# A Trainium2 kernel of mixed convolution and expert stages: TensorE's order of work in the first expert stage, with a pair's three down projections in one go and both combining products together

## The chip, the cores and the metric

The kernel runs on one core of a Trainium2 chip. The metric is device time in microseconds: median of 3 runs 613.82 us (611.83 to 615.04).

## The reference, cut to what matters

The program is a chain of eight stages on an image of 4 x 64 x 16 x 16 (1024 tokens of 64 channels): four pairs of a convolution-like mixer and a token mixer, each added to its input. The change lies in the second stage, the first expert stage:

```python
logits = flat @ router_w.T
probs = softmax(logits)
topk_probs, topk_idx = top_k(probs, 2)                 # of 8 experts
topk_probs = topk_probs / (sum(topk_probs) + 1e-09)
gates = einsum('nk,nke->ne', topk_probs, one_hot(topk_idx))
h1 = einsum('nc,ehc->neh', flat, w1)                   # 682 hidden
h3 = einsum('nc,ehc->neh', flat, w3)
h = silu(h1) * h3
y = einsum('neh,ech->nec', h, w2)
out = einsum('ne,nec->nc', gates, y)
```

## The kernel before, in words

Every stage is a block in which each engine has its own program, tied together by semaphores, and ends with a barrier of all engines (`retire`). `l0_ffn_stage` (line 584) computes the chosen experts alone. The 2 x 1024 pairs of token and expert are sorted by expert into blocks of 128 slots: 8 blocks, one for each expert, and 15 spare ones, 23 in all, in three chunks of 8. Two blocks are worked at a time, as a pair q (0 to 11), one in the upper and one in the lower half of TensorE's array; pair 11 has one block. The hidden dimension has 6 tiles of 114 (the last 112), and a unit r = 3q + u (0 to 35) is a pair with two of these tiles.

What stands in TensorE's program, in the order of a token's way:

- `dispatch(c)` (line 686) gathers a chunk's tokens with products with a 0/1 selection matrix (hot, float16), into bank 7 of PSUM; `tag(c)` and `turn_tag(c)` (lines 704 and 720) gather each slot's gate and token number the same way, into bank 7 too.
- `up(r)` (line 727): h1 and h3 of the unit's two hidden tiles, 16 products of 64 rows each, in two banks of four by turns, so that it waits until unit r - 2 is read. `down(r)` (line 749): the product with w2, 8 products of 64 columns each, added up in bank 6 over a pair's three units.
- `turn(q)` (line 764): one transpose of the pair's result, into bank 7.
- `combine(q, i)` (line 775): block i's result is added to the tokens, 2 products of 512 columns in float32r, in banks 0 and 1, by the 0/1 matrix `back`.

The other engines follow in the order of units. ScalarE: silu of h1 (line 846), in units 0 to 14 a distance tile for the selection matrices (line 828), and in units with u = 1 the copy of bank 6 of the pair before (ysb, line 860). VectorE: the product with h3 (hid, line 995), in units 0 to 15 a selection tile (hot, line 939), and in units with u = 2 from unit 5 on the weighing of the pair before, `weigh(q)` (line 976), three operations (yg, a cast and a subtraction for the two halves of yhl, lines 985 to 987), which read bank 7 and raise the semaphore y. `dispatch`, `tag`, `turn` and `combine` wait for y. GpSimd makes `back` for each block (line 670) in four buffers, so that block n waits until block n - 4 is combined. SyncE loads the spare blocks' weights into a ring of five pairs; a load waits for the last down of the pair whose place it takes (line 638).

The order of TensorE's work is written out by hand (lines 786 to 809): up(r), down(r - 2), turn at every third unit, and the two combines of a pair at the starts of the two units behind that, each by itself:

```python
if r >= 8 and r % 3 != 1:
    combine((r - 8) // 3, (r - 8) % 3)
up(r)
...
if r >= 2:
    down(r - 2)
if r >= 5 and r % 3 == 2:
    turn((r - 5) // 3)
```

Of the kernel before, what the change touches and what calls it, by code (L numbers as in the profile page):

```python
# [545 lines left out]
PAIRS0 = CHUNKS * E0 // 2  # L546
UNITS = 3 * PAIRS0
# [36 lines left out]
def l0_ffn_stage(nc, m, w, ew):  # L584
# [5 lines left out]
    with ExitStack() as ctx:  # L590
# [82 lines left out]
        def _(t):  # L673
# [12 lines left out]
            def dispatch(c):  # L686

                if c:
                    t.wait_ge(S("y"), 3 * c - 1)
                else:  # L690
                    t.wait_ge(S("xh"), 2)
                n_th = 0
                for j in range(NB):
                    t.wait_ge(S("hot"), NB * c + j + 1)
                    for x in [hot[:, c % 2, j]] + ([other[:, j // 2]] if two(c, j) else []):
                        for z in range(2):
                            for h in range(2):
                                n = width(c, h)
                                last = t.matmul(m.PS[h * C:(h + 1) * C, 7, 0:n], xh[:, z, j, :], x[:, h * HALF:h * HALF + n],
                                                start=(n_th == 0), stop=(j == NB - 1 and z == 1), skip_group_check=True, tile_position=(0, h * C))  # L700
                            n_th += 1
                last.then_inc(S("dispatch"), 1)

            def tag(c):

                t.wait_ge(S("tags"), 1)
                t.wait_ge(S("xs"), c + 1)
                if c:
                    t.wait_ge(S("y"), 3 * c)
                n_th = 0  # L710
                for j in range(NB):
                    for x in [hot[:, c % 2, j]] + ([other[:, j // 2]] if two(c, j) else []):
                        for k in range(4):
                            n = min(2 * P, BLOCKS * P - c * CHUNK - k * 2 * P)
                            last = t.matmul(m.PS[32 * k:32 * (k + 1), 7, 0:n], tags[:, j, :], x[:, 2 * P * k:2 * P * k + n],
                                            start=(n_th == 0), stop=(j == NB - 1), skip_group_check=True, tile_position=(0, 32 * k))
                        n_th += 1
                last.then_inc(S("tag"), 1)

            def turn_tag(c):  # L720

                t.wait_ge(S("tagged"), c + 1)
                for i in range(2):
                    last = t.transpose(m.PS[:, 7, (2 + i) * P:(3 + i) * P], tagged[:, i * P:(i + 1) * P], m.ident[:])
                last.then_inc(S("tag_turned"), 1)

            def up(r):
                q, u = divmod(r, 3)
                c = q // 4
                if r >= 2:  # L730
                    t.wait_ge(S("hid"), r - 1)
                if u == 0:
                    if q % 4 == 0:
                        t.wait_ge(S("xs"), c + 1)
                    if q == 0:
                        t.wait_ge(m.sem("early_w13"), 16 * 2 * E0)
                    if q >= 4:
                        t.wait_ge(S(f"wr{(q - 4) % RINGW}"), 16 * ring_dmas(q))
                for z in range(2):
                    for k in (2 * u, 2 * u + 1):  # L740
                        a, n = HT[k]
                        for i in range(len(blocks(q))):
                            rows = slice(i * C, (i + 1) * C)
                            lhsT = ew.w13[rows, q, z, a:a + n] if q < 4 else wr[rows, (q - 4) % RINGW, z, a:a + n]
                            last = t.matmul(m.PS[0:n, unit_bank(r) + i, (2 * z + k % 2) * P:(2 * z + k % 2 + 1) * P], lhsT,  # L745
                                            xs[rows, c, q % 4 * P:(q % 4 + 1) * P], start=True, stop=True, tile_position=(i * C, 0))
                last.then_inc(S("up"), 1)

            def down(r):
                q, u = divmod(r, 3)  # L750
                if r == 0:
                    t.wait_ge(m.sem("early_w2"), 16 * 2 * E0)
                if u == 0 and q >= 1:
                    t.wait_ge(S("ysb"), q)
                t.wait_ge(S("hid"), r + 1)
                for k in (2 * u, 2 * u + 1):
                    n = HT[k][1]
                    for i in range(len(blocks(q))):
                        lhsT = ew.w2[0:n, q + i * E0 // 2, k, :] if q < 4 else w2r[0:n, (q - 4) % RINGW, i, k, :]
                        last = t.matmul(m.PS[i * C:(i + 1) * C, 6, q % 2 * P:(q % 2 + 1) * P], lhsT, hid[0:n, q % 2, i, k, :],  # L760
                                        start=(k == 0), stop=(k == NJ - 1), skip_group_check=True, tile_position=(0, i * C))
                last.then_inc(S("down"), 1)

            def turn(q):
                rows = C * len(blocks(q))
                if q >= 1:
                    t.wait_ge(S("y"), q)
                if q in (0, 3, 6):
                    t.wait_ge(S("token"), q // 3 + 1)
                if q in (2, 5):  # L770
                    t.wait_ge(S("xs"), q // 3 + 2)
                t.wait_ge(S("ysb"), q + 1)
                t.transpose(m.PS[:, 7, 0:rows], ysb[0:rows, q % 2, :], m.ident[0:rows, 0:rows]).then_inc(S("turned"), 1)

            def combine(q, i):
                if i >= len(blocks(q)):
                    return
                n = turn_of[blocks(q)[i]]
                t.wait_ge(S("y"), q + 1)
                t.wait_ge(S("back"), n + 1)  # L780
                for h in range(2):
                    last = t.matmul(m.PS[:, h, :], yhl[:, q % 2, i, :], back[:, n % 4, h * HALF:(h + 1) * HALF],
                                    start=(n == 0), stop=(n == BLOCKS - 1), skip_group_check=True)
                last.then_inc(S("combine"), 1)
# [1 line left out]
            keep_warm(t, m, 5, 14)  # L786
            dispatch(0)
            for r in range(UNITS):
                if r >= 8 and r % 3 != 1:
                    combine((r - 8) // 3, (r - 8) % 3)  # L790
                up(r)
                if r in (10, 19):
                    dispatch(r // 9)
                if r in (2, 12, 21):
                    tag(r // 10)
                if r in (3, 13, 22):
                    turn_tag(r // 10)
                if r >= 2:
                    down(r - 2)
                if r >= 5 and r % 3 == 2:  # L800
                    turn((r - 5) // 3)
            down(UNITS - 2)
            down(UNITS - 1)
            combine(PAIRS0 - 3, 1)
            turn(PAIRS0 - 1)
            combine(PAIRS0 - 2, 0)
            combine(PAIRS0 - 2, 1)
            combine(PAIRS0 - 1, 0)
            t.wait_ge(S("acc"), 1)
            t.wait_ge(m.sem("y_ready"), m.backs + 1)  # L810
# [2214 lines left out]
```

## Time and profile before

| What | us |
|---|---|
| Median of 3 runs | 613.82 |
| The profiled execution | 616.36 |
| Its span, first to last instruction | 613.6 |
| TensorE busy in the span | 496.5 |
| VectorE busy | 411.4 |
| ScalarE busy | 240.4 |
| GpSimd busy | 158.2 |
| TensorE busy from 94 to 184 us | 86.01 |

The profile is of one execution. Times in a timeline are from the span's start. A line of a timeline may stand for several instructions ("x16"), and its duration then reaches from the first one's start to the last one's end. A matmul's end is modelled: products overlap, so the distance from start to start is the better measure of what a group costs. Brackets show the idle time ahead of an instruction and what ended it; "issue" means that nothing in the profile ended it. PEld is the loading of weights, which can overlap PE's products.

### The profile page before, as it was taken

What the parts mean: (1) busy time and instruction counts of PE and PEld (TensorE: products, weight loads), DVE (VectorE), ACT (ScalarE), POOL (GpSimd) and SP (SyncE); (2) the same over time, 40 slices, a digit from 0 to 9 for tenths busy, and PEclk for the clock granted to TensorE, in tenths of its full rate; (3) what the DMA queues carried; (4) which work ended last, traced back from release to release, by engine and by line L of the source; (5) the groups of instructions that cost most, each with busy time, mean ns of one, the idle gap of its engine ahead of it and who ended that gap; (6) DMA issues with size and microseconds to landing.
All of it is one profiled execution on the core that took longest, in us unless ns stands there. A gap on an engine that the chain in (4) does not pass through costs nothing. (4 is left out here: it accounts for less than half of the span.)

```text
span 613.6 us, 9578 instructions
## 1 busy us (share of the span) xinstructions
PE 496.5 (81%) x3410; PEld 324.6 (53%) x3410; DVE 411.4 (67%) x1192; ACT 240.4 (39%) x370; POOL 158.2 (26%) x150
## 2 busy tenths in 40 slices
PE   5748788999997799698899677769987879969931
PEld 4648776766776684576443444543455443335410
DVE  2593476674554663569893588587456969878966
ACT  2200447652322841182443788145712424520011
POOL 2000101986883000300100598161001050520000
PEclk9555889999997999789899887979998899989875
DMA  2820003534102500410400000030002010000000
GB/s 77 187 52 0 1 2 106 155 98 125 38 1 65 79 1 0 152 42 2 108 0 1 1 2 2 23 83 1 1 1 81 2 47 2 2 2 0 1 1 17
DMA packets 21680, 23.88 MB, mean 39 GB/s; under 512 B 11348, under 2 KB 16451, under 8 KB 21248
## 3 DMA queue, kind: packets, MB, share of 16 engines
q1 hardware_dynamic: 21632, 23.26, 14.5%
q8 instruction: 27, 0.44, 0.3%
q14 instruction: 21, 0.17, 0.1%
HBM read 19.74 MB, written 0.26 MB: 33 GB/s over the span
## 5 line engine op out<-in xcount | busy, mean ns | idle before, releaser
L670 POOL TENSOR_SCALAR l0f_back<-l0w_iota,l0f_token 128x1024 fp32r<-128x1024 f16 x23 | 65.7, 2871 | 44.1 <-DVE l0f_token L974 34.5
L208 PE MATMUL PS<-ident 128*128 128x128 f32 x420 | 63.4, 321 | 14.0 <-PEq L86 5.2
L208 PEld LDWEIGHTS PS<-ident 128*128 128x128 f32 x420 | 60.6, 233 | 16.6 <-issue 16.2
L1510 POOL TENSOR_TENSOR l2c_den<-l2c_far,l2c_den 128x1024 f32<-128x1024 f32 x16 | 37.3, 2371 | 51.3 <-ACT l2c_den L1669 51.3
L995 DVE TENSOR_TENSOR l0f_hid<-l0f_silu,PS 114x512 f32<-114x512 f32 (+1 forms) x36 | 23.8, 662 | 33.3 <-ACT l0f_silu L846 33.1
L2583 DVE SCALAR_TENSOR_TENSOR l3g_ring<-l3g_rows,l3g_ad,l_countT 128x1024 f32<-128x1024 f32 (+1 forms) x36 | 39.0, 1161 | 6.6 <-PE PS L2796 6.0
L846 ACT ACTIVATE l0f_silu<-PS 114x512 f32<-114x512 f32 (+1 forms) x36 | 20.8, 579 | 37.5 <-PE PS L745 36.2
L1519 PE MATMUL PS<-l2c_xp,l2c_wqkv 128*128 128x512 f32 x72 | 33.5, 619 | 1.3 <-ACT l2c_xp L130 1.3
L745 PE MATMUL PS<-l0f_xs,l0f_wr 64*114 64x128 f32 (+1 forms) x360 | 27.2, 281 | 0.0
L1098 PE MATMUL PS<-l1c_vrow,l1c_pos_w 112*128 112x256 f32 x112 | 25.4, 386 | 1.4 <-issue 1.4
L745 PEld LDWEIGHTS PS<-l0f_xs,l0f_wr 64*114 64x114 f32 (+1 forms) x360 | 22.3, 174 | 7.2 <-issue 6.1
L1519 PEld LDWEIGHTS PS<-l2c_xp,l2c_wqkv 128*128 128x128 f32 x72 | 14.1, 197 | 19.4 <-issue 17.9
L1098 PEld LDWEIGHTS PS<-l1c_vrow,l1c_pos_w 112*128 112x128 f32 x112 | 21.0, 189 | 6.1 <-issue 2.4
L1752 DVE TENSOR_TENSOR l2c_att<-l2c_wgt,PS 128x1024 f32<-128x1024 f32 x16 | 19.0, 1218 | 6.8 <-ACT l2c_wgt L1675 3.9
L828 ACT ACTIVATE l0f_dist<-l0w_iota,l0f_minus_mid 128x1024 f16<-128x1024 f16 (+1 forms) x20 | 21.7, 1097 | 4.4 <-DVE l0f_minus_mid L921 4.4
L1921 ACT ACTIVATE l2f_hid<-PS,l2f_b 128x512 f32<-128x512 f32 x32 | 20.3, 681 | 6.8 <-PE PS L1857 6.4
L2690 PE MATMUL PS<-l3g_hot_s,l3g_hot_t 128*128 128x512 f16 x96 | 22.0, 379 | 0.7 <-DVE l3g_hot_s L2486 0.7
L2486 DVE TENSOR_SCALAR l3g_hot_s<-l3g_iota,l3k_place 128x1024 f16<-128x1024 f16 x48 | 19.9, 481 | 0.0
L1857 PE MATMUL PS<-l2f_xs,l2f_hi 128*128 128x512 f32 x32 | 15.7, 491 | 4.6 <-ACT l2f_hid L1921 2.4
L1669 ACT ACTIVATE l2c_den<-PS,l2c_smooth 128x1024 f32<-128x1024 f32 x16 | 17.6, 1101 | 4.1 <-PE PS L1573 4.1
L2796 PE MATMUL PS<-l3g_ring,l3g_V 128*32 128x512 f32 x128 | 18.0, 681 | 1.1 <-DVE l3g_ring L2583 1.1
L1675 ACT ACTIVATE l2c_wgt<-l2c_den 128x1024 f32<-128x1024 f32 x16 | 16.8, 1056 | 4.6 <-POOL l2c_den L1510 4.2
(650 smaller groups left out, 1093.0 us busy)
## 6 DMA issues: line engine op xcount, KB each, us to landing
l0f_wr<-in_l_w SPq DMA_DIRECT2D x30, 170.5 KB
l0w_w<-in_l_w SPq DMA_DIRECT2D x16, 170.5 KB, 4.9
l0f_w2r<-l0w_w SPq DMA_DIRECT2D x15, 171.0 KB
l3k_edge<-in_edges SPq DMA_DIRECT2D x2, 1024.0 KB
l2c_wqkv<-in_l_wqkv SPq DMA_DIRECT2D x3, 384.0 KB
l0w_w<-in_l_w SPq DMA_DIRECT2D x8, 142.5 KB
l2f_raw<-in_l_w SPq DMA_DIRECT2D x2, 512.0 KB, 6.3
l1c_pos_w<-in_l_pos_w SPq DMA_DIRECT2D x1, 784.0 KB, 5.2
```

The lines of the kernel that those rows point to most:

```text
L208: t.matmul(m.PS[:, bank, 0:P], m.ident[:], m.ident[:], start=True, stop=True)
L670: g.tensor_scalar(back[:, n % 4, :], ew.iota[:], token[:, c, k, at:at + 1], None, ALU.is_equal).then_inc(S("back"), 1)
L745: last = t.matmul(m.PS[0:n, unit_bank(r) + i, (2 * z + k % 2) * P:(2 * z + k % 2 + 1) * P], lhsT, xs[rows, c, q % 4 * P:(q % 4 + 1) * P], ...
L828: a.activation(dist[:, i % 4, 0:n], ew.iota[:, 0:n], ACT.Abs, bias=minus_mid[:, c, j:j + 1]).then_inc(S("dist"), 1)
L846: a.activation(silu[0:HP, r % 2, 0:n, :], m.PS[0:HP, unit_bank(r):unit_bank(r) + n, 0:2 * P], ACT.Silu).then_inc(S("silu"), 1)
L995: v.tensor_tensor(hid[0:HP, q % 2, 0:n, 2 * u:2 * u + 2, :].rearrange("p i k f -> p i (k f)"), silu[0:HP, r % 2, 0:n, :], m.PS[0:HP, unit_ ...
L1098: last = t.matmul(m.PS[:, 4 + c, (b % 2) * N:(b % 2 + 1) * N], pos_w[:, dx, g, :], vrow[:, b, :, dx:dx + WW], start=(dx == 0), stop=(dx == ...
L1510: g_.tensor_tensor(den[:, u % R], heads(far, u), den[:, u % R], ALU.subtract).then_inc(S("exponent"), 1)
L1519: last = t.matmul(m.PS[:, bank, :], wqkv[:, j, z, :], xp[:, 2 * h:2 * h + 2, dy:dy + HH, dx:dx + WW], start=(j == 0), stop=(j == len(PAIRS ...
L1921: a.activation(hid[:, q % R, :], m.PS[:, 2 + q % 3, :], ACT.Relu, bias=b1[:, e, j:j + 1]).then_inc(S("hid"), 1)
L2583: v.scalar_tensor_tensor(out=buffer(b, h)[:, part], in0=rows[:, h, part], scalar=ad[:, b, h:h + 1], in1=countT[:, b, part], op0=ALU.is_lt, ...
L2690: last = t.matmul(seg_bank(s, h), hot_t[:, s % 2, j, :], hot_s[:, s % 2, j, h * HALF:(h + 1) * HALF], start=False, stop=(j == SLOT - 1), * ...
```

## The change

In the loop over units TensorE does a pair's three downs together in the middle unit of the next pair, where the third of them stood before, and both combines of a pair together behind the turn of the next pair. In the tail behind the loop the two combines of pair 10 stand ahead of the last turn, and those of pair 9 have moved into the loop. The other engines' programs are as they were. The name of the change also speaks of a contiguous histogram of edges; the diff has nothing of that.

```diff
@@ -786,8 +786,7 @@
             keep_warm(t, m, 5, 14)
             dispatch(0)
             for r in range(UNITS):
-                if r >= 8 and r % 3 != 1:
-                    combine((r - 8) // 3, (r - 8) % 3)
+                q, u = divmod(r, 3)
                 up(r)
                 if r in (10, 19):
                     dispatch(r // 9)
@@ -795,16 +794,19 @@
                     tag(r // 10)
                 if r in (3, 13, 22):
                     turn_tag(r // 10)
-                if r >= 2:
-                    down(r - 2)
-                if r >= 5 and r % 3 == 2:
-                    turn((r - 5) // 3)
-            down(UNITS - 2)
-            down(UNITS - 1)
-            combine(PAIRS0 - 3, 1)
-            turn(PAIRS0 - 1)
+                if q >= 1 and u == 1:
+                    for x in range(3 * (q - 1), 3 * q):
+                        down(x)
+                if q >= 1 and u == 2:
+                    turn(q - 1)
+                if q >= 2 and u == 2:
+                    combine(q - 2, 0)
+                    combine(q - 2, 1)
+            for x in range(UNITS - 3, UNITS):
+                down(x)
             combine(PAIRS0 - 2, 0)
             combine(PAIRS0 - 2, 1)
+            turn(PAIRS0 - 1)
             combine(PAIRS0 - 1, 0)
             t.wait_ge(S("acc"), 1)
             t.wait_ge(m.sem("y_ready"), m.backs + 1)
```

## Rows read from the trace of the kernel before

**Rows 1.** The page: busy time of TensorE, and DMA over 40 slices.

```profile
PE 496.5 (81%) x3410; PEld 324.6 (53%) x3410; DVE 411.4 (67%) x1192; ACT 240.4 (39%) x370; POOL 158.2 (26%) x150
...
DMA  2820003534102500410400000030002010000000
```

**Rows 2.** Windows: busy us (instructions) of each engine, clock, DMA share, GB/s.

```profile
94.00:184.00 90.00, 86.01 (x1065) 63.59 (x1066) 54.94 (x109) 42.93 (x71) 65.74 (x23) 1.00 0.31 89
...
184.00:195.00 11.00, 8.90 (x49) 8.07 (x49) 4.92 (x23) 2.08 (x3) 2.23 (x4) 0.69 0.12 31
```

**Rows 3.** Waits from 94 to 190 us: total us, times, longest.

```profile
ACT l0f_silu L846 <- PE PS L745: 36.2, 29, 1.8
...
DVE l0f_hid L995 <- ACT l0f_silu L846: 33.1, 23, 5.0
...
PEld PS L745 <- issue: 7.9, 28, 0.4
```

**Rows 4.** Timeline of PE, one period of three units: start, us, what.

```profile
154.10 1.13 PE L745 MATMUL PS<-l0f_xs,l0f_wr 64*114 64x128 f32 x16
155.16 0.66 PE L760 MATMUL PS<-l0f_hid,l0f_w2r 114*64 114x128 f32 x8
155.75 0.33 PE L773 MATMUL PS<-ident,l0f_ysb 128*128 128x128 f32 x1
155.84 0.71 PE L782 MATMUL PS<-l0f_back,l0f_yhl 128*128 128x512 f32 x2
156.48 1.13 PE L745 MATMUL PS<-l0f_xs,l0f_wr 64*114 64x128 f32 x16
...
159.78 0.74 PE L782 MATMUL PS<-l0f_back,l0f_yhl 128*128 128x512 f32 x2
160.44 1.13 PE L745 MATMUL PS<-l0f_xs,l0f_wr 64*114 64x128 f32 x16
```

**Rows 5.** Timeline of PE: groups in one go (two ups, two downs, three combines).

```profile
94.53 2.00 PE L745 MATMUL PS<-l0f_xs,l0w_w 64*114 64x128 f32 x32 [0.69 <-ACT l0f_xs L832]
...
181.36 1.09 PE L760 MATMUL PS<-l0f_hid,l0f_w2r 114*64 114x128 f32 x8
...
183.24 1.68 PE L782 MATMUL PS<-l0f_back,l0f_yhl 128*128 128x512 f32 x6
```

**Rows 6.** Timeline of DVE behind the up at 154.10.

```profile
155.97 0.69 DVE L995 TENSOR_TENSOR l0f_hid<-l0f_silu,PS 114x512 f32<-114x512 f32 x1 [1.21 <-ACT l0f_silu L846]
...
157.30 1.12 DVE L987 TENSOR_TENSOR l0f_yhl<-l0f_yg,l0f_yhl 128x128 fp32r<-128x128 f32 x1
158.35 0.69 DVE L995 TENSOR_TENSOR l0f_hid<-l0f_silu,PS 114x512 f32<-114x512 f32 x1
```

**Rows 7.** Timeline of DVE in units 14 to 16.

```profile
131.14 0.69 DVE L995 TENSOR_TENSOR l0f_hid<-l0f_silu,PS 114x512 f32<-114x512 f32 x1 [0.85 <-ACT l0f_silu L846]
...
132.43 0.88 DVE L986 CAST l0f_yhl<-l0f_yg 128x128 fp32r<-128x128 f32 x1
...
134.98 1.31 DVE L939 TENSOR_SCALAR l0f_hot<-l0f_dist,l0f_half_gap 128x896 f16<-128x896 f16 x1
136.22 0.67 DVE L995 TENSOR_TENSOR l0f_hid<-l0f_silu,PS 114x512 f32<-114x512 f32 x1
```

**Rows 8.** Timeline of PE at a dispatch, and at the last tag.

```profile
116.27 3.64 PE L699 MATMUL PS<-l0f_hot,l0f_xh 128*64 128x512 f16 x32
...
145.39 1.13 PE L745 MATMUL PS<-l0f_xs,l0f_wr 64*114 64x128 f32 x16
...
149.85 1.05 PE L715 MATMUL PS<-l0f_hot,l0f_tags 128*32 128x256 f16 x32 [0.95 <-DVE l0f_yhl L987]
```

**Rows 9.** Timeline of POOL, one of four like it.

```profile
160.68 5.66 POOL L670 TENSOR_SCALAR l0f_back<-l0w_iota,l0f_token 128x1024 fp32r<-128x1024 f16 x2 [0.68 <-PE PS L782]
```

**Rows 10.** Timeline of PE and DVE in the tail: the last turn, the last weighing.

```profile
183.04 0.27 PE L773 MATMUL PS<-ident,l0f_ysb 64*128 64x64 f32 x1
...
183.91 0.23 DVE L987 TENSOR_TENSOR l0f_yhl<-l0f_yg,l0f_yhl 128x64 fp32r<-128x64 f32 x1
```

## The prediction

> **What bounds the kernel now.** I read the page first. TensorE (PE) is busy for 81% of the span [rows 1], but that is a mean over many stages and says nothing of this change, which touches one of them. So the windows came next: the first expert stage's loop lies at 94 to 184 us of the span. There PE is busy for 86.0 of 90 us at a granted clock of 1.00 (2.4 GHz), VectorE (DVE) for 54.9, ScalarE (ACT) for 42.9, GpSimd (POOL) for 65.7 [rows 2]. The list of waits says the same from the other side: ACT waits for PE 29 times and 36.2 us, DVE for ACT's result behind it 33.1 us, and PE's weight loads stand 28 times behind "issue", 7.9 us in all, which is idle time without a releaser [rows 3]. PE is the bound of the loop, so a reordering pays by what it takes from PE's own queue, and costs by the waits it opens.
>
> The timeline of PE shows what there is to take. One period of three units runs from 154.10 to 160.44 us, 6.34 us: up, down, turn, combine, up, down, up, down, combine, and again [rows 4]. From the start of one group to the next an up (8 pairs of products) takes 1.06 us, a down (4 pairs) 0.59, a combine (2 products) 0.64 to 0.66. The same groups in a run are cheaper [rows 5]: two ups in one go take 2.00 us of busy time against 1.13 for one, so the second costs 0.87; the second of two downs costs 1.09 - 0.66 = 0.43; each further combine (1.68 - 0.73) / 2 = 0.47. So each boundary between unlike groups costs PE 0.16 to 0.19 us. It is not the wait instruction ahead of each group that costs this: the downs at 181.36 have one between them, and the turn at 155.75 is followed by a combine after 0.09 us although that too has waits, but uses the array in the same full form.
>
> **The change, part by part.** PE alone is reordered; no product, no copy and no transfer is added or taken away.
>
> Downs. Before, a pair's three downs stand behind three ups; now they stand together behind the middle up of the next pair, where the last of them stood already. Neighbouring downs rise from 1 to 24: 23 x 0.16 = 3.7 us less.
>
> Ups. With the downs gone, the ups of units 3q and 3q+1 touch. Units 12 and 21 have a tag behind them and unit 3 a tag's turn, so pairs 1, 4 and 7 are out; with units 1 and 2 that makes 10 neighbours against 2 before: 8 x 0.19 = 1.5 us less.
>
> Combines. Both products of a pair come after the next turn: 11 neighbours against 2 before, 9 x 0.18 = 1.6 us less. Gross gain: 6.8 us, and a period of 6.34 - 2 x 0.16 - 0.19 - 0.18 = 5.65 us.
>
> Now the waits, each from the chain that leads to it.
>
> *The next up.* An up waits for the product with the gate two units back (hid), since they share a bank. In the row of the steady part hid starts 1.87 us after its up's start (154.10 to 155.97) and takes 0.69; the three operations of the weighing follow and end 4.32 us after the up's start; only then comes the next hid, ending at 4.94 [rows 6]. In the new order the up that needs that hid starts 5.65 us after the first one: slack of about 0.6, no wait. The up two units behind the first starts at 1.06 + 0.08 + 1.11 + 0.97 = 3.22 us and needs a hid that ends at 2.56: no wait. In the first 16 units DVE also makes a selection tile (hot) per unit, up to 1.31 us each, and the cast in the weighing may take 0.88 us; from 131.14 to 136.89 it worked three units' hids, two such tiles and a weighing without a gap, 5.75 us, which is more than the 5.65 that PE now needs for three units [rows 7]. The bounds are 0 us (DVE makes its backlog good in time) and 2 us in all (0.5 in each of the four pairs concerned). A walk through the first 17 units by these durations gives waits of 0.3, 0.3 and 0.5 us at the ups of units 7, 8 and 17: I take 1.1 us.
>
> *Bank 7.* The two later dispatches and tags write the bank that the weighing reads. That is free about 4.46 us after the start of the up with which the turn goes (145.39 to 149.85) [rows 8]. Before a dispatch PE had 5.1 us of work in that time (up, down, turn, combine, up, down, up), and the row at 116.27 shows no wait; now it has 1.06 + 0.08 + 1.11 (a turn, 0.64 + 0.47 for two combines) + 1.93 (two ups) = 4.18. That makes 0.3 us each, or 0.8 where a selection tile is in DVE's way too: I take 0.55, twice 1.1. Before a tag PE had 3.44 us and waited 0.95 at the last one; it now has 3.31, so 0.15 more each, 0.3 us.
>
> *POOL.* Its two combining tiles (back) take 5.66 us and start when a first combine of a pair is done; at present it idles 0.68 us per pair [rows 9]. In the new order both periods are equal, POOL is busy without a break. Four buffers cover that: a tile begun 0.9 us after combine (q,0) is done 6.6 us after it at the latest and read 11.3 us after it. Cost nothing; without this cover it would be the new bound at 5.7 us, which is hardly worse.
>
> *The queue of SyncE.* Its loads wait for the last down of a pair, which stays in its place. The DMA row falls to 1 and 0 tenths in the slices from 153 us [rows 1], while the last pair's weights are used three periods behind 156.48 us, at some 171 us in the new order: nothing.
>
> *The tail.* Before, the last turn (183.04) is followed by four combining products, under which DVE weighs the last block (to 184.14) [rows 10, 5]. Now they stand ahead of the turn and nothing is left to cover the 1.24 us from turn to the last combine: 0.95 us more than before. Two of them also need the weighing before, which POOL, by then busy without a break, slows as in the steady rows (its last operation 1.12 us, at the end 0.23) [rows 6, 10]: 0.25 us. Together 1.2 us (bounds 0.9 and 1.9).
>
> Sum: -6.8 + 1.1 + 1.1 + 0.3 + 1.2 = -3.1 us. The stages behind start at a barrier and shift as they are. The profiled execution took 616.36 us (613.6 of span and 2.8 around it) and stands 2.5 us above the median of the runs, 613.82, so the sum reads 613.3 for such an execution and 610.7 for the median. The bounds of the terms (ups 0 to 2, dispatches 0.6 to 1.6, tags 0.3, tail 0.9 to 1.9) give 1.0 to 5.0 us gained.
>
> **The rivals.** *Full gain.* The waits at the ups and dispatches don't come, because DVE's backlog of selection tiles is made good in the gaps; only the tail loses. -6.8 + 1.2 + 0.3 = -5.3: 608.5 us. For it: hid waits for ACT 33.1 us in this loop [rows 3], so DVE has gaps. Against it: those 5.75 us without one.
>
> *DVE and ACT become the bound.* The weighing and the selection tiles set the pace in the first half and the weighing under a busy POOL in the second; each of some ten pairs loses 0.36 us instead of three losing 1.1 together. -3.1 - 1.1 + 3.6 = -0.6: 613.2 us. The rows speak for it up to unit 16 and against it after that, with 0.6 us of slack. The Trainium skill has a rule that would make this the outcome: TensorEngine Tiling (Array Packing), Performance Considerations, says that tiling speeds up TensorE but not the emptying of PSUM, which may become the bottleneck. By that rule the gain would end where the copies out of PSUM are full, and by the rows that holds for one part of the loop only.
>
> *Slower than before.* One mechanism could turn the sign: the weighing stretches while POOL works without a break. It stands ahead of the hid that the third next up waits for. It takes 1.76 us now (156.66, where hid ends, to 158.42) [rows 6], and half a microsecond more with the cast at 0.88 [rows 7]. The slack ends at 2.4; to lose the whole gain and 3.1 us more over ten pairs takes 0.62 us per pair beyond that, a weighing of 3.0 us. Then 616.9 us. No row shows such a one.
>
> *It does not save its boundaries.* Were the 0.16 us tied to a group's first wait and not to the form, nothing would be gained and the tail lost: 615.0 us. The two places named above speak against it.
>
> **How the numbers follow.** 0.5% of this kernel, 3.1 us, is about what a measurement can tell from no change, and the forecast lies on that line. Forecast 0.62 (half of it beyond the line), full gain 0.15, DVE and ACT as the bound 0.16, slower 0.04, boundaries not saved 0.03. Faster by over 0.5%: 0.31 + 0.15 = 0.46, rounded up to 0.47; slower: 0.06 with the part of the last case that measures so; same: 0.47. The range goes from 608.3 (full gain and a little) to 613.6 (the second rival).
>
> **What would show it.** Right: 24 downs adjoin, the period from unit 23 on is 5.65 us, the third up of a pair waits nothing, dispatches wait 0.3 to 0.8 us, tags 1.1, POOL has no idle time from 160 to 175 us, the last combine starts 1.24 us after the last turn, the stage ends 3 us sooner. Wrong: a period over 5.9 with PE waiting for hid (second rival, or the slower one), or one of 6.3 with no waits (boundaries not saved).

## The result, and the profile after

The changed kernel takes 607.49 us (median of 15 runs, 604.58 to 614.83), the kernel before in the same set 613.83 us; the ratio is 0.9893, with a 95% interval of 0.9864 to 0.9922. That is 6.6 us less (4.8 to 8.3). Ratios leave out executions in a slower state: here the one at 614.83 us, and in e11_pad23 below one of twelve, at 1582.43 us. The direction of the forecast holds, its size does not: 3.1 us were forecast and the range ended at 608.3.

The loop can be read apart from the rest. From the start of the first up to the start of the last combine it took 89.75 us before (94.53 to 184.28) and 84.56 after (95.34 to 179.90): 5.2 us. The forecast for this stretch was 3.1.

PE's timeline of one period in the changed kernel, which answers to [rows 4]:

```profile
151.33 1.13 PE L745 MATMUL PS<-l0f_xs,l0f_wr 64*114 64x128 f32 x16
152.39 0.33 PE L773 MATMUL PS<-ident,l0f_ysb 128*128 128x128 f32 x1
152.48 1.18 PE L782 MATMUL PS<-l0f_back,l0f_yhl 128*128 128x512 f32 x4
153.58 2.01 PE L745 MATMUL PS<-l0f_xs,l0f_wr 64*114 64x128 f32 x32
155.52 1.53 PE L760 MATMUL PS<-l0f_hid,l0f_w2r 114*64 114x128 f32 x24
156.98 1.13 PE L745 MATMUL PS<-l0f_xs,l0f_wr 64*114 64x128 f32 x16
```

Three units now take five groups of PE's work and 5.65 us (151.33 to 156.98), as forecast, against nine groups and 6.34. The further downs cost 0.44 each (1.53 for 24 products against 0.66 for 8), the further combine 0.46.

PE's timeline at the places where the forecast had put waits, in order of time: the up of unit 7, dispatch, tag, dispatch, tag.

```profile
108.44 1.13 PE L745 MATMUL PS<-l0f_xs,l0w_w 64*114 64x128 f32 x16 [0.46 <-DVE l0f_hid L997]
...
115.84 3.64 PE L699 MATMUL PS<-l0f_hot,l0f_xh 128*64 128x512 f16 x32 [0.46 <-DVE l0f_yhl L989]
...
125.14 1.06 PE L715 MATMUL PS<-l0f_hot,l0f_tags 128*32 128x256 f16 x32 [1.03 <-DVE l0f_yhl L989]
...
138.88 3.42 PE L699 MATMUL PS<-l0f_hot,l0f_xh 128*64 128x512 f16 x31
...
147.45 1.05 PE L715 MATMUL PS<-l0f_hot,l0f_tags 128*32 128x256 f16 x32 [0.30 <-DVE l0f_yhl L989]
```

The first dispatch and tag wait as forecast (0.46 and 1.03 us). The second dispatch waits nothing where 0.55 was forecast, and the second tag 0.30 where it waited 0.95 before [rows 8] and 1.1 was forecast. Why these two came out shorter can be read from DVE's timeline of the same period as above, to be held against [rows 6]:

```profile
153.20 0.69 DVE L997 TENSOR_TENSOR l0f_hid<-l0f_silu,PS 114x512 f32<-114x512 f32 x1 [1.42 <-ACT l0f_silu L848]
153.80 0.28 DVE L987 TENSOR_TENSOR l0f_yg<-PS,l0f_slot_gate 128x128 f32<-128x128 f32 x1
154.12 0.42 DVE L988 CAST l0f_yhl<-l0f_yg 128x128 fp32r<-128x128 f32 x1
154.58 0.29 DVE L989 TENSOR_TENSOR l0f_yhl<-l0f_yg,l0f_yhl 128x128 fp32r<-128x128 f32 x1
155.45 0.69 DVE L997 TENSOR_TENSOR l0f_hid<-l0f_silu,PS 114x512 f32<-114x512 f32 x1 [0.58 <-ACT l0f_silu L848]
```

The subtraction (the last line but one) takes 0.29 us, where it took 1.12. The weighing ends 3.54 us after its up's start (151.33 to 154.87), where it ended after 4.32, and DVE then idles 0.58 us where it had gone on at once. GpSimd is busy in one stretch for this part, against pairs with gaps of 0.68 in [rows 9]:

```profile
153.36 25.44 POOL L670 TENSOR_SCALAR l0f_back<-l0w_iota,l0f_token 128x1024 fp32r<-128x1024 f16 x9 [1.91 <-PE PS L782]
```

The tail, PE's timeline (with [rows 10] and the last row of [rows 5]):

```profile
176.18 1.53 PE L760 MATMUL PS<-l0f_hid,l0f_w2r 114*64 114x128 f32 x12
177.63 1.19 PE L782 MATMUL PS<-l0f_back,l0f_yhl 128*128 128x512 f32 x4
178.76 0.27 PE L773 MATMUL PS<-ident,l0f_ysb 64*128 64x64 f32 x1
179.90 0.73 PE L782 MATMUL PS<-l0f_back,l0f_yhl 128*128 128x512 f32 x2 [0.88 <-DVE l0f_yhl L989]
```

The combines of pair 10 follow the downs at once, and the last one starts 1.14 us after the last turn with 0.88 us of waiting: the exposed weighing of the forecast.

### The profile page after: what moved, and what is told of

Read it like the earlier page. It is cut to its first block and busy times, and to the rows that moved or that the text cites. A ratio compares the mean times of both kernels' runs of the same rounds, so it can differ in the third digit from the quotient of the medians.

```text
span 605.3 us, 9578 instructions
## 1 busy us (share of the span) xinstructions
PE 488.6 (81%) x3410; PEld 323.6 (53%) x3410; DVE 406.1 (67%) x1192; ACT 240.3 (40%) x370; POOL 158.4 (26%) x150
## 5 line engine op out<-in xcount | busy, mean ns | idle before, releaser
L1521 PE MATMUL PS<-l2c_xp,l2c_wqkv 128*128 128x512 f32 x72 | 31.8, 593 | 1.2 <-ACT l2c_xp L130 1.2
L745 PE MATMUL PS<-l0f_xs,l0f_wr 64*114 64x128 f32 (+1 forms) x360 | 25.6, 278 | 0.0
L1242 DVE TENSOR_TENSOR l1c_prod<-l1c_proj,l1c_lam 128x512 f32<-128x512 f32 x16 | 9.9, 686 | 12.8 <-ACT l1c_lam L1182 12.8
```

The source lines that it names most:

```text
L1521: last = t.matmul(m.PS[:, bank, :], wqkv[:, j, z, :], xp[:, 2 * h:2 * h + 2, dy:dy + HH, dx:dx + WW], start=(j == 0), stop=(j == len(PAIRS ...
```

## The experiments

Loop times (first up to last combine) come from each kernel's one profile. The kernels before and after were profiled twice each and their loops agree within 0.02 us, so this measure tells 0.1 us apart, where the program's time tells 2 us.

| Kernel | Loop, us | to before | Program, ratio to before |
|---|---|---|---|
| before, and once more | 89.75, 89.74 | | |
| after, and once more | 84.56, 84.54 | -5.19 | 0.9893 (0.9864 to 0.9922) |
| e1_downs | 87.50 | -2.25 | 0.9947 (0.9929 to 0.9966) |
| e2_combines | 88.32 | -1.43 | 0.9977 (0.9937 to 1.0016) |
| e3_tail | 83.83 | -5.92 | 0.9900 (0.9866 to 0.9934) |
| e4_fill_full | 95.74 | +5.99 | single run |
| e5_fill_same | 86.50 | -3.25 | single run |
| e6_pool_late | 91.94 | +2.19 | single run |
| e7_sub_more | 90.20 | +0.45 | 1.0065 (1.0033 to 1.0096) |
| e8_best | 84.41 | -5.34 | 0.9890 (0.9845 to 0.9934) |
| e10_pad | 94.39 | +4.64 | 1.0051 (1.0016 to 1.0085) |
| e11_pad23 | 89.69 | -0.06 | 1.0012 (0.9978 to 1.0046) |

**The two halves of the change.** The downs alone:

```diff
-                if r >= 2:
-                    down(r - 2)
+                if r >= 4 and r % 3 == 1:
+                    for x in range(r - 4, r - 1):
+                        down(x)
...
-            down(UNITS - 2)
-            down(UNITS - 1)
+            for x in range(UNITS - 3, UNITS):
+                down(x)
```

> The kernel before with the three downs of a pair together and the combines where they were. Boundary theory (each boundary between unlike groups costs PE 0.16 to 0.19 us): 23 new down neighbours and, as nothing stands between them any more, 8 new up neighbours, 3.7 + 1.5 us, less about 1.2 us of new waits ahead of dispatch and tags (PE has 3.9 and 3.1 us of work where bank 7 is free after 4.5): the stage from its first up to the addition to X ends 4.0 us sooner than before. Rival (the gain of the change lies in later stages, by their clock): the stage gains no more than 1 us and the program time moves as it likes.

The combines alone (and the tail of the change):

```diff
-                if r >= 8 and r % 3 != 1:
-                    combine((r - 8) // 3, (r - 8) % 3)
...
+                if r >= 8 and r % 3 == 2:
+                    combine((r - 8) // 3, 0)
+                    combine((r - 8) // 3, 1)
...
-            combine(PAIRS0 - 3, 1)
-            turn(PAIRS0 - 1)
             combine(PAIRS0 - 2, 0)
             combine(PAIRS0 - 2, 1)
+            turn(PAIRS0 - 1)
```

> The kernel before with only the two combines of a pair together behind the turn, and the tail of the change. Boundary theory: 9 new neighbours x 0.18 = 1.6 us, tags wait 0.45 us less each because 3.9 us of work stand ahead of them in place of 3.44, the tail loses 0.95 us: the stage is 1.5 us shorter, which with the downs' part makes up the change's 5.2. Rival (the downs alone do it): nothing or a loss of the tail's 1 us.

The combines gave 1.43 us, as expected. The downs gave 2.25 where 4.0 were expected, and together the halves make 3.7 of the change's 5.2. In e1_downs PE waits more than in either kernel, at the second dispatch and the second tag (PE's timeline), and the subtraction is the long one of before (DVE's timeline of the period behind them):

```profile
139.44 3.42 PE L699 MATMUL PS<-l0f_hot,l0f_xh 128*64 128x512 f16 x31 [0.62 <-DVE l0f_yhl L988]
...
149.45 1.05 PE L715 MATMUL PS<-l0f_hot,l0f_tags 128*32 128x256 f16 x32 [1.54 <-DVE l0f_yhl L988]
```

```profile
157.18 1.12 DVE L988 TENSOR_TENSOR l0f_yhl<-l0f_yg,l0f_yhl 128x128 fp32r<-128x128 f32 x1
```

The two later tags of e1_downs wait 2.47 us together, against 1.51 before, and its two later dispatches 1.10 against nothing: 2.1 us more, where 1.2 were expected. The up of unit 7 waits 0.47. In e2_combines all subtractions take 0.29 us, but now the cast ahead of them is the long one:

```profile
155.69 1.02 DVE L986 CAST l0f_yhl<-l0f_yg 128x128 fp32r<-128x128 f32 x1
```

In the steady part the three operations of the weighing take 1.84 us together before and in e1_downs, 1.66 in e2_combines and 1.07 in the changed kernel, from the start of the first to the end of the last. So neither half shortens the weighing much by itself, and only both together bring it to 1.07. With the downs alone, boundaries go out of PE's queue and PE comes to wait for the weighing instead.

**What a boundary costs.** In the changed kernel, one product with 32 moving columns was put between a pair's downs, once in the form of the full array, once in the form of the downs. Both fillers go to a free part of the downs' bank and disturb the downs' sums there; all of the kernel's own work is still done.

```diff
                     for x in range(3 * (q - 1), 3 * q):
                         down(x)
+                        if x < 3 * q - 1:
+                            t.matmul(m.PS[:, 6, 256:288], m.ident[:], m.ident[:, 0:32], ...)
```

```diff
+                            t.matmul(m.PS[0:C, 6, 256:288], m.ident[0:HP, 0:C], m.ident[0:HP, 0:32], ..., tile_position=(0, 0))
```

> The changed kernel with one product of the full array form (128 rows, 128 columns, 32 moving columns, to a free part of bank 6) between a pair's downs, 24 in all; with e5_fill_same it measures a boundary by itself. Form theory (a change of the array's form costs it): a filler costs its own 0.03 to 0.1 us and two boundaries, 0.3 us, a run of three downs takes some 0.7 us more than without, and the loop from first up to last combine some 8 us more. Rival (the cost hangs on a group's first wait): it costs no more than the filler of e5_fill_same.

> As e4_fill_full, but the filler has the form of the downs around it (114 rows, 64 columns at the first column tile, 32 moving columns). Form theory: it costs its own 0.03 to 0.1 us, a run of three downs takes 0.1 to 0.2 us more than without, the loop 1 to 2.5 us. Rival: as much as e4_fill_full.

PE's timeline of a run of three downs in e4_fill_full:

```profile
154.42 0.66 PE L760 MATMUL PS<-l0f_hid,l0f_w2r 114*64 114x128 f32 x8
155.00 0.41 PE L801 MATMUL PS<-ident 128*128 128x32 f32 x2
155.34 0.66 PE L760 MATMUL PS<-l0f_hid,l0f_w2r 114*64 114x128 f32 x8
155.93 0.41 PE L801 MATMUL PS<-ident 128*128 128x32 f32 x2
156.27 0.66 PE L760 MATMUL PS<-l0f_hid,l0f_w2r 114*64 114x128 f32 x8
156.86 1.13 PE L745 MATMUL PS<-l0f_xs,l0f_wr 64*114 64x128 f32 x16
```

It takes 2.44 us (154.42 to 156.86), against 1.46 without fillers (155.52 to 156.98 above): 0.49 per filler. In e5_fill_same the same run takes 1.69 us (150.71 to 152.40), 0.115 per filler:

```profile
150.71 0.66 PE L760 MATMUL PS<-l0f_hid,l0f_w2r 114*64 114x128 f32 x8
...
152.40 1.13 PE L745 MATMUL PS<-l0f_xs,l0f_wr 64*114 64x128 f32 x16
```

A filler with two changes of form costs 0.375 us more, 0.19 a change, at the upper end of the forecast's 0.16 to 0.19. The filler in full form also loads 128 weight columns in place of 64, and what that costs is part of the 0.375, so that this is an upper bound for the change of form. Both fillers cost more than expected: the run of three downs grew by 0.98 us where 0.7 were expected and by 0.23 where 0.1 to 0.2 were, and the loop by 11.2 us over the changed kernel's where 8 were expected (e5_fill_same: 1.9, within its 1 to 2.5). A second price, free of the weight columns, stands in the kernel before, where the first turn is followed by an up, and most others by a combine, which has the turn's own form:

```profile
106.95 0.33 PE L773 MATMUL PS<-ident,l0f_ysb 128*128 128x128 f32 x1
107.21 1.13 PE L745 MATMUL PS<-l0f_xs,l0w_w 64*114 64x128 f32 x16
```

From turn to up it is 0.26 us, from turn to combine 0.09 [rows 4]: 0.17 for the change. The form theory holds, not the one of the first wait.

**The phase of GpSimd's tiles.** In the kernel before, an even block's tile was made to wait for one combine more:

```diff
-                    g.wait_ge(S("combine"), n - 3)
+                    g.wait_ge(S("combine"), n - 3 + (n % 2 == 0))
```

> The kernel before, in which GpSimd's tile for an even block waits for one more combine, so that its two tiles of a pair start 2.4 us later in a period; TensorE's order and the weighing are as before. Phase theory (a cast or subtraction of VectorE that starts in the first 1.2 us of a GpSimd tile is held to its end): the subtraction, 1.12 us before at 0.14 us behind a tile's start, takes 0.29, and the cast takes longer instead, if it starts behind the tile's start; the loop is within 0.5 us of before, since nothing waits for it. Rival (the order of TensorE's products, by reads or writes of PSUM, makes the subtraction long): it stays at 1.12 us.

DVE's and GpSimd's timelines:

```profile
157.07 0.69 DVE L995 TENSOR_TENSOR l0f_hid<-l0f_silu,PS 114x512 f32<-114x512 f32 x1 [1.21 <-ACT l0f_silu L846]
157.67 0.28 DVE L985 TENSOR_TENSOR l0f_yg<-PS,l0f_slot_gate 128x128 f32<-128x128 f32 x1
157.99 1.01 DVE L986 CAST l0f_yhl<-l0f_yg 128x128 fp32r<-128x128 f32 x1
159.04 0.29 DVE L987 TENSOR_TENSOR l0f_yhl<-l0f_yg,l0f_yhl 128x128 fp32r<-128x128 f32 x1
```

```profile
157.81 5.66 POOL L670 TENSOR_SCALAR l0f_back<-l0w_iota,l0f_token 128x1024 fp32r<-128x1024 f16 x2 [2.87 <-PE PS L782]
```

TensorE's order is that of before, and the subtraction takes 0.29 us. Now the cast, which starts 0.18 us behind the tile's start, is held to 1.19 us behind it. The phase theory holds for these operations. The weighing as a whole is only 0.18 us shorter (1.66 for 1.84), so this run moves the long operation and does not show what a short weighing is worth; the next one does. The loop grew by 2.19 us where 0.5 was allowed. For 1.83 of them I had missed the reason: the last tile comes late as well, and the last combine waits for it.

**A longer weighing in the changed kernel.** The subtraction was done four times with the same values.

```diff
...
+                for _ in range(3):
+                    do(v.tensor_tensor(yhl[:, q % 2, 0:n, C:2 * C], yg[:, q % 2, 0:n, :], yhl[:, q % 2, 0:n, 0:C], ALU.subtract))
```

> The changed kernel with the last operation of the weighing done four times (same values), so that the weighing is some 0.8 us longer, about what the forecast had assumed by taking 1.12 us for that operation. If the waits of PE hang on the weighing's length: dispatches and tags wait 0.5 to 0.9 us more each, the last combine 0.8, ups in the first 17 units some 0.5 in all; the stage is 3 to 5 us longer than with the change, and the ups of the steady part wait nothing (slack 0.6 us). If DVE has room everywhere: under 1 us longer.

The loop is 5.64 us longer than with the change, above the 3 to 5 expected. PE's timeline in the tail:

```profile
180.55 1.20 PE L782 MATMUL PS<-l0f_back,l0f_yhl 128*128 128x512 f32 x4 [0.81 <-DVE l0f_yhl L991]
181.68 0.27 PE L773 MATMUL PS<-ident,l0f_ysb 64*128 64x64 f32 x1
183.60 1.22 PE L782 MATMUL PS<-l0f_back,l0f_yhl 128*128 128x512 f32 x2 [1.65 <-DVE l0f_yhl L991]
```

The waits that grew are those at the dispatches (0.46 to 1.05, 0 to 0.33), the tags (1.03 to 1.92, 0.30 to 1.28), the up of unit 8 (by 0.9) and the two combines of the tail (0 to 0.81, 0.88 to 1.65): 5.3 us. The period of the steady part stayed at 5.65 us, without a wait, with a weighing of 1.96 us there, counted as in the prediction from the end of hid (0.98 with the change, 1.76 before). So the weighing's length is worth more than five times itself in this loop, and not at the ups of the steady part but at the readers of bank 7 and in the tail.

The kernel as a whole is slower than before (1.0065), by 4.0 us (2.0 to 5.9), but only 0.45 us of that lie in the loop. In its one profile 2.25 us more lie directly behind it: from the last combine to the addition to X it took 5.73 us against 3.48, at a mean granted clock of 0.50 against 1.00. The 16 products there, in e7_sub_more and in before:

```profile
185.65 3.65 PE L815 MATMUL PS<-l0f_fold,l0f_acc 128*128 128x64 f32 x16 [0.83 <-ACT l0f_acc L868]
```

```profile
185.75 1.97 PE L813 MATMUL PS<-l0f_fold,l0f_acc 128*128 128x64 f32 x16 [0.83 <-ACT l0f_acc L866]
```

PE had waited 0.81 and 1.65 us in the tail just before. Whether these waits brought the clock down was not tested: e5_fill_same, with 0.88 us of wait ahead of its last combine like the changed kernel, took 5.25 us there at 0.65, the changed kernel 3.57 and 3.63 at 1.00 and 0.96.

**Versions of the tail and of the places before bank 7.** With the combine of pair 9, the last turn and the two combines of pair 10 in the order of before:

```diff
                     combine(q - 2, 0)
-                    combine(q - 2, 1)
+                    if r < UNITS - 1:
+                        combine(q - 2, 1)
...
+            combine(PAIRS0 - 3, 1)
+            turn(PAIRS0 - 1)
             combine(PAIRS0 - 2, 0)
             combine(PAIRS0 - 2, 1)
-            turn(PAIRS0 - 1)
```

> The changed kernel with the tail of the kernel before: one combine of pair 9 behind the last downs, the last turn, then the two of pair 10, which cover the last weighing. Tail theory: the wait of 0.88 us ahead of the last combine goes, stage 0.8 us shorter than the change, 6.0 shorter than before. Rival (GpSimd, busy without a break, is the bound of the tail, and its last tile comes later): the last combine waits for back instead, and the stage is as long as with the change.

```profile
175.03 0.73 PE L782 MATMUL PS<-l0f_back,l0f_yhl 128*128 128x512 f32 x2
175.69 0.27 PE L773 MATMUL PS<-ident,l0f_ysb 64*128 64x64 f32 x1
175.89 1.86 PE L782 MATMUL PS<-l0f_back,l0f_yhl 128*128 128x512 f32 x6
```

Six combining products follow the turn in 1.86 us, against 1.68 in [rows 5], so nearly without a wait; the loop is 0.73 us shorter than the change's (0.8 expected) and the shortest of all, 5.9 us under before. Then the downs were put ahead of the dispatches and tags, on top of that:

```diff
+                early = {10: 2, 19: 5, 12: 3, 21: 6}.get(r)
+                if early is not None:
+                    for x in range(3 * early, 3 * early + 3):
+                        down(x)
                 if r in (10, 19):
                     dispatch(r // 9)
...
-                if q >= 1 and u == 1:
+                if q >= 1 and u == 1 and r not in (10, 13, 19, 22):
```

> The changed kernel with the tail of e3_tail, and the three downs of units 10, 13, 19 and 22 ahead of the dispatches and tags (of units 10, 12, 19, 21) instead of behind them, so that they cover the weighing. Wait theory: the waits of 0.46 (dispatch), 1.03 and 0.30 us (tags) go, and 0.73 us in the tail as e3_tail measured: the loop is 2.5 us shorter than with the change, 7.7 shorter than before, ratio to before 0.987. Rival (VectorE's own chain, which starts later behind a later dispatch, gives it back at the next ups): the loop is no shorter than with e3_tail.

```profile
122.55 1.06 PE L715 MATMUL PS<-l0f_hot,l0f_tags 128*32 128x256 f16 x32
...
127.47 0.30 PE L773 MATMUL PS<-ident,l0f_ysb 128*128 128x128 f32 x1 [1.37 <-DVE l0f_token L982]
```

The tag no longer waits, but the next turn does, 1.37 us for token, and the turn behind the last tag stands 0.89 us, there without a releaser in the profile. The token comes out of the tag, and a later tag makes it late. The loop is 0.6 us longer than e3_tail's. The expectation of 2.5 us failed; the rival had the sign right and the wrong wait.

**What lies behind the loop.** The two profiles of before and after differ by 8.3 us in span, 5.2 of it in the loop. To see whether the rest belongs to the change, the loop of the changed kernel was filled up to the length of before.

```diff
             combine(PAIRS0 - 2, 1)
+            keep_warm(t, m, 5, 44)
             turn(PAIRS0 - 1)
```

> The changed kernel with 44 filler products (0.12 us each, 5.2 us) ahead of the last turn, so that the loop is as long as before and all that comes behind it starts when it did. If the change's gain is the loop's 5.2 us and nothing else: ratio to before 0.997 to 1.003. If a further gain lies in later stages whatever their start: 0.994 to 0.996.

A filler product turned out to take 0.226 us, so that 9.9 us were added instead of 5.2. The loop is 4.64 us longer than before and the program 3.1 us (1.0 to 5.2), in accord with the loop, but not the test meant. With 23 products in place of 44:

> The changed kernel with 23 filler products (0.226 us each, 5.2 us) ahead of the last turn: the loop is as long as before. If the change's gain is the loop's 5.2 us and what lies behind it scatters by itself: ratio to before 0.997 to 1.003. If later stages gain too whatever their start: 0.994 to 0.996.

The loop is back at 89.69 us and the ratio at 1.0012 (0.9978 to 1.0046): with its 5.2 us given back, no gain of the change is seen, though the interval would still hold one of 1.3 us. Last, each kernel once more:

> The kernel before once more, for its profile: its stage from the third to the fourth addition to X (the last expert stage but one) took 63.7 us in the one profile and 60.1 in the changed kernel's. If these 3.6 us are a matter of the granted clock in a single execution, this profile may show either; if they belong to the kernel before, 63.7 again. The loop takes 89.7 to 89.8 us.

> The changed kernel once more, for its profile: loop 84.5 to 84.6 us; its second to last expert stage either 60.1 or 63.7 us by the clock it is granted, or 60.1 again if that belongs to the change.

The windows from the third to the fourth addition to X, in before, in before once more, in after and in after once more (the third number from the end is the granted clock):

```profile
394.43:458.15 63.72, 54.99 (x286) 29.63 (x287) 42.31 (x152) 29.32 (x47) 12.68 (x24) 0.89 0.11 26
```

```profile
393.70:453.83 60.13, 51.57 (x286) 27.82 (x287) 42.36 (x152) 29.49 (x47) 12.66 (x24) 0.94 0.12 28
```

```profile
389.33:449.43 60.10, 51.68 (x286) 27.91 (x287) 42.24 (x152) 29.55 (x47) 13.07 (x24) 0.94 0.12 28
```

```profile
389.49:453.20 63.71, 54.98 (x286) 29.64 (x287) 42.32 (x152) 29.31 (x47) 12.74 (x24) 0.89 0.11 26
```

Either kernel takes either time, 60.1 us at a mean clock of 0.94 and 63.7 at 0.89. The 3.6 us by which the first two profiles differed here are an execution's own.

## Why the prediction was right or wrong

**Right.** PE bounds the loop; a boundary between unlike groups costs 0.16 to 0.19 us and goes with the form, not with the wait (e4_fill_full, e5_fill_same); the gross gain, 6.8 us forecast, to which the 5.2 measured and the 1.4 of waits below add up within 0.2; a period of 5.65 us; no wait at the third up, also with a weighing of 1.96 us; SyncE and GpSimd no bound, GpSimd busy without a break; the place of the tail's loss.

**Wrong: the sum of the waits**, 3.7 us forecast. By place, as measured: ups 0.6 (0.46 at unit 7 and 0.14 at unit 8, none at unit 17) for 1.1; dispatches 0.46 for 1.1; tags 1.33 together against 1.51 before, so 0.2 less, for 0.3 more (the last one fell from 0.95 to 0.30, the first grew from 0.56 to 1.03, as it had not waited 0.95 before); tail 0.85 (the 0.95 forecast less 0.1, since the last combine came 1.14 us behind the turn and not 1.24, and nothing at the combines of pair 10) for 1.2; and the wait of 0.3 us that a down had for ysb before went away, which I had left out. That makes 1.4 us, and 6.8 - 1.4 = 5.4, against 5.2 measured.

**The step that failed** lies behind most of what was forecast too much: the 0.5 at unit 17 (the weighing three units ahead of it takes 0.87 us where it took 2.35), the 0.55 at the second dispatch, 0.8 at the last tag and 0.25 in the tail. *Bank 7*, *The next up* and *The tail* took the weighing's end from the rows of before, 4.32 to 4.46 us after its up, as a fixed property of DVE's chain. It was a property of the old rhythm. In the kernel before a first combine starts GpSimd's tile 0.9 us behind it, and the second tile then starts just ahead of the subtraction, which is held for 0.83 us. I had noted that a cast may take 0.88 us and a subtraction 1.12 or 0.23, and read that as the slowness of DVE beside a busy GpSimd. But the trace of before also had short ones beside a busy GpSimd: the subtractions of the first three pairs, at 109.43, 115.36 and 124.58 us, of the same size and with GpSimd at work without a break from 105.20 to 128.38.

```profile
124.58 0.29 DVE L987 TENSOR_TENSOR l0f_yhl<-l0f_yg,l0f_yhl 128x128 fp32r<-128x128 f32 x1
```

From my reading I concluded that a GpSimd without a break would make it worse. It is not the load that decides but where in the tile the operation starts, and the change moves that. e6_pool_late shows it without a touch to PE. e1_downs, which keeps the old rhythm, keeps the subtraction at 1.12 us from its fifth weighing on, and gains 2.25 us only.

A second error went the other way and hid part of the first. e7_sub_more has a weighing 0.2 us longer than I had assumed (its last one 0.8), and its waits come to 7.0 us (5.64 and the change's 1.4), not 3.7. An estimate for the assumed length, by 5.8 us of loop for each of weighing (5.64 over 0.98), is 7.0 - 5.8 x 0.2 - 0.8 = 5.0. So even for the length that it assumed the forecast had priced the waits too low; in e7_sub_more the tags wait 3.20 us together, for 2.2 forecast, and the combines of pair 10 wait 0.81, for 0.25. That the forecast missed by 2.1 us and not by more owes something to luck.

**The rivals.** What happened is the first one, full gain (-5.3 in the loop), with a reason other than the one it was given; it had 0.15. DVE and ACT became no bound. The slower one had the right quantity, the weighing, at the wrong place. By its sum the gain is gone at some 2.7 us (the slack's end at 2.4 and 0.31 for each of ten pairs); e7_sub_more at 1.96 already has a loop 0.45 us longer than before, since the dispatches, tags and tail pay for it and the ups have slack. Its point of decision was too high by some 0.8 us, because it counted the ups alone among those that wait for the weighing.

**Range and chances.** The median of 607.49 lies 0.8 us under the range, while the loop's gain of 5.2 us would have put it at 608.6. The ratio's interval holds a gain of 5.2 us, and the filled-up kernel shows none beyond that, as far as its interval tells (to 1.3 us). What the last 1.1 us of the median are was not told apart from an execution's scatter.

## What to carry to other kernels

Where one engine is full and its queue alternates between kinds of work, count the neighbours of unlike form and price a boundary from a place in the trace where two of a kind already adjoin; that part of the forecast, 6.8 us, came out within 0.2. A duration on another engine is not a constant when the rhythm changes: if the same operation shows two durations in the rows, find what sets them before using either, and list every reader of its result, since a wait is paid at each. And a stretch between two fixed instructions tells 0.1 us apart where the program's time tells 2.

## What the runs showed of the hardware

A cast or subtraction of the weighing that starts between 0.1 and 1.2 us behind the start of a GpSimd tile (float16 in, 2.83 us) is held and ends 1.2 to 1.4 us behind it: the subtraction from 0.14 (1.12 us), the cast from 0.18 (1.01), 0.28 (0.92), 0.49 (0.82) and 0.77 us (0.42). From there the subtraction takes its 0.29 us, at 1.2 to 2.5 us behind the start too (e7_sub_more), and the cast 0.23 at 1.6 us; casts from 2.04 and 2.55 us on were held again, to the tile's end. Subtractions that started within 0.06 us of a tile's start were not held (0.29 to 0.31 us), and the tile took 2.94 to 2.98 us in place of 2.83 (e7_sub_more, e2_combines, e8_best). The operation that reads PSUM and a small operand (yg, 0.28 us) was never held. The Trainium skill (SBUF — State Buffer, Who interferes with whom) says that the two engines share a pair of ports by an exclusive lock, and that the loser is blocked for the whole instruction; the runs agree that it blocks and doesn't slow down, but the subtraction was let through after 1.2 of 2.83 us. The measurement decides: here it was not held for the whole tile.

A change of form cost PE up to 0.19 us; the Trainium skill (TensorEngine Tiling (Array Packing), Key Properties) says that a change of tiling mode drains the engine. That a change costs time agrees with it (e4_fill_full and e5_fill_same); a drain itself no row shows.
